# Selective-scan kernel on eight cores: the sum over the scan's states leaves VectorE and TensorE for ScalarE copies and accumulating DMAs into DRAM

## What was changed

VectorE's accumulations, the keep matmuls and the addition of their sum go. ScalarE copies all four turned pieces of step m, each scaled by its C, into one of three 1 MB buffers `terms`, and GpSimd issues one DMA for each m that adds the buffer to one of two sums in DRAM (`y_rows`), even and odd m in turn; the first of each sum is written without adding (the skip term x_act*D, and m = 0). A sum's next DMA waits for its last to land. After each issue GpSimd writes one column (`even`) and waits for it. At a unit's end SyncE reads both sums back into SBUF (`y_back`, the buffers of the convolution), and TensorE adds them while it turns them. The transposes of the state now use two PSUM banks (2 and 4) in turn. The feed is written in four 128x512 pieces, two for each half, and only the last piece of a half signals. The buffers of z and of the FFN's tanh are dropped: z lives in `fused`, and the tanh is written in `hm`. In the mixer's end, all four pieces of z are made first and the turned y multiplied after. The planner's steps, waits and estimates change accordingly, so the order of the whole program is planned anew.

```diff
@@ -35,9 +35,12 @@
 LN_EPS = 1e-5
 RMS_EPS = 2.0 ** -23
 
-KEPT = (0,)
-MIX_BANK, TURNED, DECAY_BANKS = 5, (2,), (6, 7)
-NDEC, NST, NB = len(DECAY_BANKS), 3, 3
+MIX_BANK, TURNED, DECAY_BANKS = 5, (2, 4), (6, 7)
+NDEC, NST, NB, NTERM = len(DECAY_BANKS), 3, 3, 3
+
+TERMS, SUMS = NS + 1, 2
+sum_of, sum_no = lambda m: (m + 1) % SUMS, lambda m: m // SUMS + 1
+term_of = lambda m: m // NS * TERMS + 1 + m % NS
 
 
...
+        step("SP", 100, "y_in", u, after=[("POOL", "add_up", NS * (u + 1) - 1)] + [sp(u + 1, 1)] * (u + 1 < NU), lag=9000)
+
         def gate(d):
-            use("project_z", u, d, parts=[(1712, [sp(u, 1)] * (u + 1 == NU))], readers=[("ACT", 500), ("DVE", 600)])
+            use("project_z", u, d, parts=[(1712, [])], readers=[("ACT", 500), ("DVE", 600)],
+                also=[("POOL", "keep_resid", min(u + 1, NU - 1)), ("ACT", "turn_in", min(u + 1, NU - 1), KD - 1)] +
+                     [("DVE", "project_out", u - 1, UK // 2 - 1)] * (u + 1 == NU))
 
         def gated(d, bank=MIX_BANK):
-            use("turn_y", u, d, parts=[(450, [("DVE", "accumulate", NS * (u + 1) - 1, UK - 1), ("DVE", "keep_out", u),
+            use("turn_y", u, d, parts=[(880, [("SP", "y_in", u),
                                               ("POOL", "keep_resid", min(u + 1, NU - 1))])],
                 readers=[("DVE", 600)], bank=bank)
 
         if u + 1 < NU:
             for d in range(ND):
...
-                if k in KEPT:
-                    step("PE", 896, "keep", m, k, after=[("ACT", "accumulate", m, k)] + [("DVE", "keep_out", u - 1)] * (n == 0))
-        step("DVE", 660, "keep_out", u, after=[("PE", "keep", NS * (u + 1) - 1, KEPT[-1])])
-
-    reader = lambda k: "ACT" if k in KEPT else "DVE"
+                step("PE", 470, "turn_h", m, k, after=[("DVE", "scan", m, 1), ("ACT", "term", t // UK, t % UK)] + [("ACT", "skip", 0, ND - 1)] * (t < 0))
+                step("ACT", 613, "term", m, k, after=[("PE", "turn_h", m, k), ("ACT", "skip", u, ND - 1)] +
+                     ([("POOL", "add_up", m - NTERM)] if n >= NTERM else [("SP", "skip_out", u)] * n))
+            step("POOL", 1400, "add_up", m, after=[("ACT", "term", m, UK - 1), ("POOL", "add_up", m - SUMS)] +
+                 [("SP", "skip_out", u)] * (n == 1), lag=11500)
+
...
@@ -485,7 +490,8 @@
         xnT = sb("xnT", [P, 2, KD, UT])
         delta = sb("delta", [P, 2, ND, UT])
         du = sb("du", [P, 2, ND, UT])
-        y = sb("y", [P, 2, UK, DI])
+        terms = sb("terms", [P, NTERM, UK, DI])
...
@@ -501,12 +506,11 @@
         b_sb = sb("b_sb", [P, NB, UT])
         carry_sb = sb("carry_sb", [P, ND, NS])
         first_decay = sb("first_decay", [P, ND, NS])
-        kept = sb("kept", [P, DI])
         b_rows = nc.dram_tensor("b_rows", (NU, NS, UT), F32, kind="Internal").ap()
+        y_rows = nc.dram_tensor("y_rows", (NU, SUMS, P, UK * DI), F32, kind="Internal").ap()
...
         fused = xl_xn_f
 
 
-        z_of = lambda u, d: z_sb[:, d % 2, :] if u + 1 < NU else conv[:, d, :]
         e_sb, ln_sb = conv_in[:, :, 0:UT], conv
+
+        y_back = [conv_in[:, :, 0:UT], conv[:, :, :]]
 
...
@@ -639,11 +644,11 @@
         seq_start = lambda u: u % PER_SEQ == 0
         seq_goes_on = lambda u: u % PER_SEQ + 1 < PER_SEQ
 
-        def sums(m, k):
-
-            if k in KEPT:
-                return S["kept_read"], len(KEPT) * m + KEPT.index(k) + 1
-            return S["y_acc"], len(BY_VECTOR) * m + BY_VECTOR.index(k) + 1
+        def landed(term):
+
+            u, n = divmod(term, TERMS)
+            m = NS * u + n - 1
+            return (S[f"added_{sum_of(m)}"], 16 * sum_no(m)) if n else (S["skipped"], 16 * (u + 1))
 
...
@@ -726,7 +731,19 @@
                         b, at = u // PER_SEQ, u % PER_SEQ * UT + k * P
                         sp.dma_start(out[b, at:at + P, :], unit(u)[:, k, :]).then_inc(S["stored"], 16)
 
-                take(order["SP"], dict(load=load, b_out=b_out, b_fetch=b_fetch, ffn_out=ffn_out))
+                def skip_out(u):
+
+                    sp.wait_ge(*freed("skip", u, ND - 1))
+                    sp.dma_start(y_rows[u, 0], flat(terms[:, TERMS * u % NTERM])).then_inc(S["skipped"], 16)
+
+                def y_in(u):
+
+                    sp.wait_ge(S["delta_done"], delta_no(min(u + 1, NU - 1)))
+                    for s in range(SUMS):
+                        sp.wait_ge(S[f"added_{s}"], 16 * NS // SUMS * (u + 1))
+                        sp.dma_start(y_back[s], y_rows[u, s].rearrange("p (k d) -> p k d", d=DI)).then_inc(S["y_in"], 16)
...
@@ -807,10 +824,10 @@
                     g.wait_ge(S["u_done"], ND * (u + 1))
                     G.tensor_tensor(du[:, u % 2], delta[:, u % 2], u_act[:, :, :], ALU.mult).then_inc(S["du_done"], 1)
 
-                def feed(m, half):
-                    u, of = m // NS, slice(half * ND // 2, (half + 1) * ND // 2)
+                def feed(m, d):
+                    u, half = m // NS, d * 2 // ND
                     g.wait_ge(S["du_done"], delta_no(u, half))
-                    if half == 0:
+                    if d == 0:
 
                         g.wait_ge(*b_in(m))
                         if m >= NST:
@@ -819,12 +836,25 @@
                             if seq_goes_on((m - NST) // NS):
 
                                 g.wait_ge(S["carry_done"], carry_no(m - NST))
-                    ins = G.tensor_tensor(state[:, m % NST, of, :], du[:, u % 2, of, :],
-                                          b_sb[:, m % NB, :].unsqueeze(1).to_broadcast([P, ND // 2, UT]), ALU.mult)
-                    if seq_start(u):
-                        ins.then_inc(S["drive_done"], 1)
+                    ins = G.tensor_tensor(state[:, m % NST, d, :], du[:, u % 2, d, :], b_sb[:, m % NB, :], ALU.mult)
+                    if d % (ND // 2) == ND // 2 - 1:
+                        ins.then_inc(S["drive_done" if seq_start(u) else "fed"], 1)
+
+                def add_up(m):
+                    u, n = divmod(m, NS)
+                    to, done = y_rows[u, sum_of(m)], S[f"added_{sum_of(m)}"]
+                    g.wait_ge(S["term_done"], UK * (m + 1))
+                    if sum_no(m) > 1:
+                        g.wait_ge(done, 16 * (sum_no(m) - 1))
+                    if n == 0:
+                        g.dma_start(to, flat(terms[:, term_of(m) % NTERM])).then_inc(done, 16)
                     else:
-                        ins.then_inc(S["fed"], 1)
+                        if n == 1:
+                            g.wait_ge(S["skipped"], 16 * (u + 1))
+                        g.dma_start(to, flat(terms[:, term_of(m) % NTERM]), accum_op=ALU.add).then_inc(done, 16)
+
+                    G.memset(even[:, :], 0.0).then_inc(S["pool_even"], 1)
+                    g.wait_ge(S["pool_even"], m + 1)
 
...
@@ -1003,8 +1030,11 @@
 
                 def skip(u, d):
                     a.wait_ge(*filled("skip", u, d))
-                    A.activation(y[:, u % 2, :, d * P:(d + 1) * P], mix_bank("skip", u, d).rearrange("p (k d) -> p k d", d=P), ACT.Copy)\
-                        .then_inc(S["bank_free"], 1)
+                    if d == 0 and u:
+
+                        a.wait_ge(*landed(TERMS * u - NTERM))
+                    A.activation(terms[:, TERMS * u % NTERM, :, d * P:(d + 1) * P],
+                                 mix_bank("skip", u, d).rearrange("p (k d) -> p k d", d=P), ACT.Copy).then_inc(S["bank_free"], 1)
 
                 def decay_of(m, d):
...
 
-                def accumulate(m, k):
+                def term(m, k):
                     u, n = divmod(m, NS)
-                    if k in KEPT:
-                        a.wait_ge(S["hT_ps"], UK * m + k + 1)
+                    a.wait_ge(S["hT_ps"], UK * m + k + 1)
+                    if k == 0:
                         if n == 0:
                             a.wait_ge(*freed("turn_c", u))
-                        if m:
-
-                            a.wait_ge(S["kept_sum"], m)
-                        A.activation(kept[:, :], bank(TURNED[k % len(TURNED)]), ACT.Copy, scale=csb[:, u % 2, k, NS + n:NS + n + 1])\
-                            .then_inc(S["kept_read"], 1)
+                        if term_of(m) >= NTERM:
+
+                            a.wait_ge(*landed(term_of(m) - NTERM))
+                    A.activation(terms[:, term_of(m) % NTERM, k, :], bank(TURNED[k % len(TURNED)]), ACT.Copy,
+                                 scale=csb[:, u % 2, k, NS + n:NS + n + 1]).then_inc(S["term_done"], 1)
 
                 def project_z(u, d):
                     a.wait_ge(*filled("project_z", u, d))
-                    if u + 1 == NU:
-
-                        a.wait_ge(S["delta_done"], delta_no(u))
-                    elif d >= 2:
-
-                        a.wait_ge(*freed("turn_y", u, d - 2))
-                    A.activation(z_of(u, d), mix_bank("project_z", u, d), ACT.Tanh).then_inc(S["tanh_z_done"], 1)
+                    if d == 0:
+
+                        a.wait_ge(S["resid_done"], min(u + 2, NU))
+                        if u + 1 == NU:
+
```

(81 more changed lines are left out.)

42 lines of the change are left out of this document (17 added, 25 removed).

## The computation

```python
def _fp4_ffn(x):          # h = layernorm(x); weights and inputs rounded to an FP4 grid in blocks of 16
    gate = fp4_linear(x, w_gate)
    y = fp4_linear(x, w_up)
    h = jax.nn.silu(gate) * y
    return fp4_linear(h, w_down)

def _L0_attn_ref(x, ...):
    xn = x * lax.rsqrt(jnp.mean(x * x, axis=-1, keepdims=True) + EPS) * norm_w
    x_ssm, x_gate = jnp.split(xn @ w_in, 2, axis=-1)
    xc = depthwise_conv(x_ssm, conv_w, 4 taps) + conv_b
    x_act = _silu(xc)
    dt_low, B_ssm, C_ssm = jnp.split(x_act @ w_x, [DT_RANK, DT_RANK + D_STATE], axis=-1)
    delta = jax.nn.softplus(dt_low @ w_dt + 2 * b_dt)
    A = -jnp.exp(A_log)
    # for each of 16 states n and each of 512 channels:
    #   h_t = exp(delta_t * A_n) * h_(t-1) + (delta_t * x_act_t) * B_t[n];   y_t = sum_n C_t[n] * h_t
    y_ssm = _selective_scan(x_act, delta, A, B_ssm, C_ssm) + x_act * D
    return (y_ssm * _silu(x_gate)) @ w_out + x

x = x + 0.5 * ffn(layernorm(x)); x = x + attn(layernorm(x)); x = x + 0.5 * ffn(layernorm(x))
```

## Where the time went without the edit

| | before |
|---|---|
| median of 3 runs | 894.76 us (892.61 to 895.17) |
| the profiled execution | 894.26 us, span of its slowest core 892.5 us |
| spans of the 8 cores | 888.2 to 892.5 us |
| granted TensorE clock | 0.898 to 0.904 of full |
| DMA | 25.65 MB, mean 29 GB/s, of which 64 broadcasts of one row of B (256 KB each, 3.1 us to landing) |

### One profiled run, no edit

How to read it: one execution, slowest core, us unless ns; L and a number is a source line. 1 busy time by engine, 2 the same in 40 slices (tenths; PEclk the granted TensorE clock), 3 DMA queues, 4 the chain that set the end, 5 groups by cost and what they waited for, 6 DMA issues and landing times.

```text
span 892.5 us, 9728 instructions; the slowest of 8 cores (888.2 to 892.5 us)
## 1 busy us (share of the span) xinstructions
PE 705.6 (79%) x2900; PEld 439.9 (49%) x2900; DVE 801.4 (90%) x1051; ACT 491.3 (55%) x1018; POOL 486.4 (54%) x357
## 2 busy tenths in 40 slices
PE   0679998686679678886787797789598969889896
PEld 0356646444246455653355464436355645556664
DVE  6798878899999999998999999998999999999873
ACT  3736565873485455584586449657455445553331
POOL 2624313855367865585558956454985656560311
PEclk9999989798779789997999698898679988999998
DMA  8100010100000100000100110110001100100000
GB/s 260 10 0 2 0 38 0 48 24 25 25 24 12 37 24 24 25 25 24 38 24 12 36 36 25 30 26 24 30 25 41 30 25 30 36 7 7 12 13 19
DMA packets 20389, 25.65 MB, mean 29 GB/s; under 512 B 5536, under 2 KB 11552, under 8 KB 20336
## 3 DMA queue, kind: packets, MB, share of 16 engines
q1 hardware_dynamic: 20336, 25.02, 9.6%
HBM read 22.79 MB, written 2.23 MB: 28 GB/s over the span
## 4 chain that ended last, share of the span: by engine, by line
PE 33%; DVE 32%; issue 17%; ACT 12%; POOL 4%; DMA 1%; DVEq 0%; POOLq 0%; SPq 0%; ACTq 0%
DVE state L1419 11%; PE ps L1259 10%; PE ps L1286 6%; DVE y L1442 6%; PE ps L1195 6%; DVE conv L1365 3%; ACT ps L1018 2%; PE ps L1173 2%; PE ps L1205 2%; PE ps L1232 2%; POOL state L822 1%; ACT summed L915 1%; PE ps L1149 1%; PE ps L1271 1%; ACT kept L1040 1%
## 5 line engine op out<-in xcount | busy, mean ns | idle before, releaser
L822 POOL TENSOR_TENSOR state<-du,b_sb 128x1024 f32<-128x1024 f32 x128 | 306.1, 2413 | 175.4 <-PE ps L1195 163.8
L1419 DVE TENSOR_TENSOR_SCAN state<-ps,state 128x1024 f32<-128x1024 f32 x128 | 291.8, 2280 | 7.8 <-ACT ps L1018 7.4
L1195 PE MATMUL ps<-ident,state 128*128 128x128 f32 x1024 | 185.8, 311 | 99.2 <-DVE y L1442 74.6
L1195 PEld LDWEIGHTS ps<-ident,state 128*128 128x128 f32 x1024 | 132.8, 157 | 208.9 <-DVE y L1442 129.1
L1018 ACT ACTIVATE ps<-delta,a_neg 128x511 f32<-128x511 f32 x256 | 167.0, 682 | 119.4 <-DVE state L1419 117.9
L1259 PE MATMUL ps<-wgu,xqT 128*128 128x352 f32 x512 | 181.2, 482 | 12.3 <-ACT xqT L1055 6.6
L1442 DVE SCALAR_TENSOR_TENSOR y<-ps,csb,y 128x512 f32<-128x512 f32 x192 | 141.5, 737 | 22.8 <-PE ps L1195 22.3
L1259 PEld LDWEIGHTS ps<-wgu,xqT 128*128 128x128 f32 x512 | 93.9, 199 | 65.2 <-issue 27.5
L1286 PE MATMUL ps<-wd,hqT 128*128 128x256 f32 (+1 forms) x384 | 105.8, 412 | 6.9 <-ACT hqT L1093 6.8
L855 POOL TENSOR_TENSOR hq<-hq,h_scale 128x704 f32<-128x704 f32 x32 | 48.3, 1511 | 99.3 <-DVE hq L595 99.3
L1286 PEld LDWEIGHTS ps<-wd,hqT 128*128 128x128 f32 (+1 forms) x384 | 72.2, 201 | 36.3 <-issue 14.0
(11 more groups left out here) (149 smaller groups left out, 1007.7 us busy)
## 6 DMA issues: line engine op xcount, KB each, us to landing
b_sb<-b_rows SPq DMA_DIRECT2D x64, 256.0 KB, 3.1
tokens<-in_L_attn_x SPq DMA_DIRECT2D x4, 512.0 KB, 9.9
out<-tokens SPq DMA_DIRECT2D x16, 128.0 KB, 1.7
win<-in_L_attn_w_in SPq DMA_DIRECT2D x1, 1024.0 KB, 10.7
y<-in_L_ffn_w_down SPq DMA_DIRECT2D x1, 704.0 KB, 8.6
delta<-in_L_ffn_w_gate SPq DMA_DIRECT2D x1, 512.0 KB, 5.4
du<-in_L_ffn_w_up SPq DMA_DIRECT2D x1, 512.0 KB, 8.9
wout<-in_L_attn_w_out SPq DMA_DIRECT2D x1, 512.0 KB, 10.3
```

Of the source, the lines that this page charges most:

```text
L822: ins = G.tensor_tensor(state[:, m % NST, of, :], du[:, u % 2, of, :], b_sb[:, m % NB, :].unsqueeze(1).to_broadcast([P, ND // 2, UT]), ALU ...
L1195: last = T.transpose(bank(TURNED[k % len(TURNED)])[:, d * P:(d + 1) * P], state[:, m % NST, d, k * P:(k + 1) * P], ident[:, :])
L1419: V.tensor_tensor_scan(flat(state[:, m % NST, of, :]), flat(decay[:, at:at + ND // 2, :]), flat(state[:, m % NST, of, :]), 0.0, ALU.mult, ...
```

## Measured

Change in run time: +0.39%.

| | before | changed |
|---|---|---|
| median of 20 runs | 894.73 us | 898.55 us |
| ratio of the changed kernel to the one before | | 1.0039 (95% interval 1.0021 to 1.0058) |
| profiled execution; span of its slowest core | 894.26; 892.5 us | 893.56; 891.8 us |
| spans of the 8 cores | 888.2 to 892.5 us | 870.9 to 891.8 us |
| granted TensorE clock | 0.898 to 0.904 | 0.841 to 0.870 |

Some executions of any kernel here are slower, with a lower granted clock on the cores of one die; the ratios and all times of the experiments leave those out, and without its own the changed kernel's median is 897.85 us.

The account below looks back on a forecast made before the run. VectorE was taken to set the pace, with GpSimd becoming a second limit. Of VectorE's 144 us saved, 60 us would come off the scan stretch and 20 us be added at the end: net 40, 855 us, range 800 to 935.

Parts of the forecast that it names:

- VectorE sets the pace, and falls to about 657 us: Where the change acts: VectorE, busy 801.4 of 892.5 us, loses 192 accumulations (141.5 us) and falls to about 657 us.
- ScalarE rises to about 622 us, GpSimd to 576: Busy times: ScalarE's 256 copies instead of 64 raise 491.3 to about 622 us; 64 DMA issues bring GpSimd to about 576.
- A half takes 3.9 us at least, from the scan to its decays and back: Scan stretch: scan and next exponentials wait for each other, 3.9 us a half, 128 times 505 us, of 644 us.
- GpSimd becomes a second limit, as its queue is in order: Scan stretch: GpSimd's about 576 us lie nearly all in 644 us; waits for a copy or earlier sum hold feeds up.
- 60 us off the stretch from the first to the last feed: First feed to last, 644 us before: the change was taken to shorten this stretch by 60 us.
- 20 us more at the end, for the last sum and the read-back: Kernel's end: the last unit waits for its last sum and two 1 MB reads, adding 20 us.
- The way to the other side: each 1 MB step takes 10.7 us and two don't overlap, 955 us: Scan stretch: 64 accumulating DMA steps make it 685 us instead of 644, kernel 955 us; chance of slower 0.35.

Follow-up runs that it names:

- the new order: Changed kernel without the sums' DMAs, one-column writes and read-back, all engines' order planned anew for free sums: 856.82 us in the quickest of four executions.

## Review

### Why the prediction was wrong

The prediction was 855 us; the kernel took 898.55, a ratio of 1.0039 (1.0021 to 1.0058).

The main cause, as far as the runs settle it: the scans became shorter, and the order of work planned around the sum's way through DRAM gave the time away again between the units and at the end. The four units' scans became 50 us shorter (639.7 to 589.8 us), and 26 us went to a pause of 35 us before the third unit and 22 us to the tail after the last scan (80.7 to 102.2 us). The planner had been told of 11.5 us for a sum's step to land and 9 us for the read-back. With the sum's DMAs and the read-back left out and the order planned for that, the quickest of four executions took 856.8 us, some 41 us less, with a pause of 22.5 and a tail of 81.9 us. With only the order planned as if the latencies were nothing, the kernel took 957 us: the pause shrank to 15.6 us, but on the slowest core GpSimd's issues waited 54 us for landed sums and TensorE 52 for the read-back. Some of the cost is direct in the measured order too: with the read-back alone left out the kernel took 12 us less. With the DMAs and their one-column writes left out and the order kept, it took the same 897 us. That kernel held VectorE for 82 us instead of 66 and had a wait of 6.6 us that the changed kernel has not, so what the DMAs cost directly stays open. Only two other orders were planned, they differ in more than the pause and the tail, and a plan's luck is part of each of these numbers.

The second cause is of like size: VectorE kept about half of the time it was to lose, as it was held beside GpSimd. From the time that kernels in the same order gained or lost with their held time (0.6 to 1.0 us for each us), the 45 us more of it are worth 27 to 45 us, which is an estimate.

Point by point:

- *VectorE sets the pace, and falls to about 657 us.* It fell to 726.7. This term was mis-sized by 70 us. VectorE's instructions that only touch SBUF were held while GpSimd worked: 66 us of held time instead of 21, on the core medians. GpSimd had more instructions, in longer rows. Held time is the sum, over these instructions, of what each took above its usual duration. That it is paid is shown by three kernels in the same order and by cores of one execution: feeds of 128x1024 instead of two 128x512 gave 108 us of held time and 927 us, leaving out the one-column write after each issue 162 us and 980 us, and 128 more such writes 54 us and 891 us; and in the changed kernel the four cores on which one instruction was held for 9.0 us after the pause took 156 us for the third unit's scans, the other four 146. It is no exact measure: with the DMAs left out it was 82 us at an unchanged time. The prediction had counted the feeds' pieces as neutral and did not speak of the one-column write, and they were what kept the change near the kernel before.
- *ScalarE rises to about 622 us, GpSimd to 576.* 598.8 and 581.5. An issue took 0.86 us and the write after it 0.37 us, together 1.24 where 1.4 was taken.
- *A half takes 3.9 us at least, from the scan to its decays and back.* The mechanism was right: VectorE waited 44.4 us for the decays where it had waited 7.4. A half took 4.6 us on average (589.8 us over 128), where it had taken 5.0.
- *GpSimd becomes a second limit, as its queue is in order.* Not by its own time: the feeds ended some 10 us before their scans (median), and with 59 us less of GpSimd's work the kernel took 897.1 us. It was a limit for VectorE, by holding it.
- *60 us off the stretch from the first to the last feed.* This step failed. The prediction worked this figure out from no row. The first feed started at 146.0 instead of 150.0 us and the last at 776.0 instead of 794.3, on the slowest cores: 14 us; from the first to the last scan it is 19 us (151.0 to 784.9 instead of 153.5 to 806.5). The scans alone gained 50 us, but the sum took for granted that the next unit would be ready when they ended. The third unit's products were ready at 487 us instead of 491, with the second unit's scans over at 455 instead of 484.
- *20 us more at the end, for the last sum and the read-back.* The size was right, 22 us, and the reason not, so the hit is luck: with the read-back left out the tail stayed at 102.6 us, with the DMAs left out at 102.4. TensorE began to turn the last sum 28 us after the last scan with the read-back or without it, behind FFN tiles which the order had put there; the tail shrank to 81.9 us only in the new order. What the read-back did stop were the scans of the second unit, where TensorE stood 10.1 us for it on the slowest core.
- *The way to the other side: each 1 MB step takes 10.7 us and two don't overlap, 955 us.* A step took 10.3 us from issue to landing, but two sums in turn overlapped, and in the measured order no engine waited longer than 4.2 us at a time for a step to land, on any core. The order planned without latencies came to 957 us; that this is so near the 955 is chance, as GpSimd waited there for a landed sum at 13 of its 60 issues that add, not at each.

### What to carry to other kernels

Work taken off the busiest engine pays only as far as the next link is ready: look at what starts the next stage, and when, before booking the gain of the stage itself. A sum through DRAM with 10 us of latency has a price even where engines hardly wait for it, in the order that hides it; and a latency that the plan takes too short (9 us for a read-back that took up to 20) stops the engine that stands for it, and all that its order holds behind. And when VectorE's SBUF-only instructions run beside GpSimd, look at their maxima, not at their means: rows of GpSimd's instructions without a wait between them can hold VectorE to the end of the row, and smaller pieces and a short self-wait let it in.

### What the runs showed of the hardware that was not expected

- A 0.88 us VectorE instruction stood for 9.84 us, to the end of a row of twelve feeds that GpSimd ran back to back in 14.9 us, and a 0.17 us one for 11.1 us beside feeds of 128x1024. A one-column write of GpSimd and its wait for it ended such rows: with one after every second feed the longest hold was 2.1 us on every core, where four cores had had one of 9.0 us. Scans, with one operand in PSUM, were never held (2.22 to 2.29 us on the slowest core). Why a waiting VectorE isn't served between two feeds of a row was not tried.
- 64 DMAs of 1 MB from SBUF to DRAM, 67 MB on each of 8 cores, had a median of 10.3 us from issue to landing with the two sums in turn: the 60 that add 10.4 us (7.8 to 15.7), the 4 that only write 8.2 us (4.4 to 10.3). The plain 256 KB broadcasts beside them went from 3.1 to 7.0 us (at most 18.9), and leaving the 64 out, which took the writes after them away too, did not change the time. Of the cost of one DMA, the Trainium skill, page "DMA: Bandwidth & Descriptors", section "Anatomy of one DMA — SWDGE (gpsimd) path", gives a fit of about 2 us plus the bytes over 436 GB/s, which is an estimate of 4.4 us for 1 MB; the 10.3 us measured for an accumulating one beside seven other cores is over twice that.
- TensorE's granted clock fell from 0.90 to 0.86 of full on the slowest cores (its busy time from 705.6 to 671.6 us, not by the 81.5 us that the keep matmuls had taken). The missing matmuls alone don't explain it: in the new order, without them too, four cores had 0.89 to 0.91. Rows at the lower clock are longer: the FFN's 128x352 matmuls took 505 ns on average instead of 482. What the lower clock adds to the kernel's time was not tried.
